# Order of the feed-forward rows around the output statistics in a fused RWKV-6 and FP4 kernel

### What does this kernel compute?

```python
def attn(x):                              # x: (4, 1024, 256) after the norm; 4 heads of 64
    dxa = shift(x) - x
    lora_h = tanh((x + dxa * miu_x) @ A_lora).reshape(b, t, 5, -1)
    miu = lambda_ + einsum('btfi,fic->fbtc', lora_h, B_lora)
    w_in, k_in, v_in, r_in, g_in = x[None] + dxa[None] * miu
    k, v, r, g = k_in @ Wk.T, v_in @ Wv.T, r_in @ Wr.T, silu(g_in @ Wg.T)
    w = td_miu + tanh(w_in @ td_A) @ td_B
    # per head: y_t = r_t @ (S + u * k_t^T v_t);  S = diag(exp(-exp(w_t))) S + k_t^T v_t
    y = wkv6(r, k, v, w, u)
    yn = (y - mean(y)) * rsqrt(var(y) + eps) * gamma + beta     # over the 64 of a head
    return yn * g @ Wo.T

def ffn(x):                               # weights (704, 256), (704, 256), (256, 704)
    def fp4_linear(x, w):
        return fp4(x) @ fp4(w).T          # fp4: blocks of 16 scaled by their maximum / 6, rounded to 0, 0.5, 1, 1.5, 2, 3, 4, 6
    h = silu(fp4_linear(x, w_gate)) * fp4_linear(x, w_up)
    return fp4_linear(h, w_down)

xn = layernorm(x)
out = x + attn(xn) + ffn(xn)
```

### What does the change do?

In a front, VectorE takes unit 4's product and row 0's addition before the output statistics, and GpSimd scales row 2 before it adds stream V. In chunk 0 the two groups of down-weight transposes and their copies move from behind the levels to between levels 2 and 3 and between levels 4 and 5. In `finish` all three engines take units 5 to 7 interleaved with rows 1 to 3 in another order. The magnitudes of the weights (bfloat16) are kept in the buffer `sg`, in place of a buffer of their own.

```diff
         hv = sb("hv", [P, 4, NB, BLOCK + 1])
         hmg = sb("hmg", [P, I], BF16)
-        wmg = sb("wmg", [P, 2, PIECE], BF16)
         hsc = sb("hsc", [P, 2, 2, 2 * NB])
...
         def row_blocks(b):
             return row_padded(b)[:, :, 0:BLOCK]
+
+        def weight_binades(n):
+            return blocked(sg[:].rearrange("p u c -> p (u c)").bitcast(BF16)[:, (n % 2) * PIECE:(n % 2 + 1) * PIECE])
         def weight_values(n):
...
                 gate_up(step, 4)
                 down(step, 0)
+                gate_up(step, 5)
                 hidden_transposes(step, 1)
-                down(step, 1)
-                gate_up(step, 5)
                 gate_up(step, 6)
                 gate_up(step, 7)
+                down(step, 1)
+                y_transposes(step)
                 hidden_transposes(step, 2)
-                y_transposes(step)
                 down(step, 2)
                 hidden_transposes(step, 3)
...
                 if tail:
                     down(step - 1, 3)
+                else:
+                    weight_transposes(GU_GROUPS)
                 level(step, 3)
                 gate_up(step, 1)
                 level(step, 4)
+                if not tail:
+                    weight_transposes(GU_GROUPS + 1)
                 gate_up(step, 2)
                 level(step, 5)
...
                 up(3)
                 if not tail:
-                    weight_transposes(GU_GROUPS)
-                    weight_transposes(GU_GROUPS + 1)
                     pe.wait_ge(s_wev, len(weight_groups))
...
                 if n >= 2:
                     act.wait_ge(s_wq, n - 1)
-                act.activation(blocked(wmg[:, n % 2]), weight_values(n), ACT.Abs, scale=HALF_STEP).then_inc(s_wabs, 1)
+                act.activation(weight_binades(n), weight_values(n), ACT.Abs, scale=HALF_STEP).then_inc(s_wabs, 1)
             def head_abs(step):
...
                 hidden(step, 0)
                 silu(step, 4)
+                silu(step, 5)
                 hidden(step, 1)
-                silu(step, 5)
+                silu(step, 6)
                 hidden_abs(step, 2)
-                silu(step, 6)
                 silu(step, 7)
                 hidden_abs(step, 3)
+                affine(step)
                 hidden(step, 2)
-                affine(step)
                 hidden(step, 3)
             def levels(step, more=True, tail=True):
                 silu(step, 0)
+                if not tail:
+                    weight_copy(GU_GROUPS)
                 silu(step, 1)
                 keep_block(step, 4)
+                if not tail:
+                    weight_copy(GU_GROUPS + 1)
                 silu(step, 2)
                 if not tail:
...
                 keep_far(step)
                 last_keys(step)
-                if not tail:
-                    weight_copy(GU_GROUPS)
-                    weight_copy(GU_GROUPS + 1)
                 if more:
                     head_xnt(step + 1)
...
             def weight_round(n):
                 v.wait_ge(s_wabs, n + 1)
-                round_to_grid(weight_values(n), blocked(wmg[:, n % 2])).then_inc(s_wq, 1)
+                round_to_grid(weight_values(n), weight_binades(n)).then_inc(s_wq, 1)
             def combine(st, o, count, eps, sign=1):
...
                 v.wait_ge(s_habs, before(step, 4) + b + 1)
                 round_to_grid(row_blocks(b), blocked(hmg[:])).then_inc(s_hqn, 1)
-
-            def ffn_row(step, b):
-                ffn_product(step, 2 * b)
-                ffn_product(step, 2 * b + 1)
-                ffn_scale(step, b)
-                ffn_round(step, b)
             def add_down(step, b):
...
                 y_bonus(prev)
                 shift_mix(step)
-                y_stats(prev)
                 ffn_product(prev, 4)
                 add_down(prev, 0)
+                y_stats(prev)
                 add_state(prev)
                 if step + 1 < CHUNKS:
...
             def finish(step):
                 y_bonus(step)
+                ffn_product(step, 4)
                 y_stats(step)
-                ffn_product(step, 4)
                 add_down(step, 0)
                 ffn_product(step, 5)
+                ffn_scale(step, 2)
+                ffn_product(step, 6)
+                ffn_round(step, 2)
+                ffn_product(step, 7)
                 add_down(step, 1)
-                ffn_scale(step, 2)
-                ffn_round(step, 2)
-                ffn_row(step, 3)
+                ffn_scale(step, 3)
                 gated(step)
+                ffn_round(step, 3)
                 add_down(step, 2)
                 add_attention(step)
...
                 add_x_decay(step)
                 add_x(step, K_MIX, 1)
+                scale_hidden(prev, 2)
                 add_x(step, V_MIX, 2)
-                scale_hidden(prev, 2)
                 add_x(step, R_MIX, 3)
                 head_scale(step)
```

### Where does the old version spend its time?

How to read it: one execution, slowest core, us unless ns; L and a number is a source line. 1 busy time by engine, 2 the same in 40 slices (tenths; PEclk the granted TensorE clock), 3 DMA queues, 4 the chain that set the end, 5 groups by cost and what they waited for, 6 DMA issues and landing times. The chain is left out here.

```text
span 740.2 us, 16483 instructions
## 1 busy us (share of the span) xinstructions
PE 640.9 (87%) x7002; PEld 472.6 (64%) x7002; DVE 571.4 (77%) x919; ACT 309.1 (42%) x554; POOL 265.3 (36%) x160
## 2 busy tenths in 40 slices
PE   0468568999989998999989998999899998999776
PEld 0124557577856686568846686568757785568664
DVE  1479875987889789887889788887888775977733
ACT  1214263352726344442727254443626263522412
POOL 2154123730363315531264216431273124441320
PEclk9969898999999999999999999999999998999989
DMA  6300000000000000010000100000000000000000
GB/s 194 128 0 1 2 2 1 1 28 19 16 0 1 30 31 1 1 29 31 2 0 1 31 31 1 1 28 32 2 0 1 2 31 1 1 0 32 1 1 28
DMA packets 14088, 13.80 MB, mean 19 GB/s; under 512 B 2048, under 2 KB 13760, under 8 KB 14016
## 3 DMA queue, kind: packets, MB, share of 16 engines
q1 hardware_dynamic: 14016, 12.76, 5.2%
HBM read 8.56 MB, written 4.19 MB: 17 GB/s over the span
## 5 line engine op out<-in xcount | busy, mean ns | idle before, releaser
L1338 POOL TENSOR_TENSOR xx<-xx,xnt 128x1024 f32<-128x1024 f32 x32 | 80.0, 2499 | 87.0 <-DVE xx L1024 87.0
L383 PE MATMUL ft<-wdn,raw 128*128 128x256 f32 (+1 forms) x384 | 99.2, 401 | 3.6 <-ACT raw L765 3.6
L1344 POOL TENSOR_TENSOR raw<-hv,hsc 128x704 f32<-128x704 f32 x32 | 44.4, 1387 | 151.1 <-DVE hv L947 151.1
L350 PE MATMUL gu<-wgu_hi,xqt_hi 128*128 128x352 f32 x256 | 92.9, 363 | 5.7 <-DVE hv L1039 5.7
L341 PE MATMUL pair<-xx,wproj 128*128 128x512 f32 x192 | 88.7, 612 | 2.9 <-POOL xx L1338 2.9
L383 PEld LDWEIGHTS ft<-wdn,raw 128*128 128x128 f32 (+1 forms) x384 | 70.7, 195 | 28.1 <-issue 15.9
L350 PE MATMUL gu<-wgu_hi,xqt_lo 128*128 128x352 f32 x256 | 83.6, 327 | 0.0
L350 PE MATMUL gu<-wgu_lo,xqt_hi 128*128 128x352 f32 x256 | 83.5, 326 | 0.0
L1096 DVE TENSOR_TENSOR rk_all<-rk_all,dt 128x1024 f32<-128x1024 f32 x48 | 58.8, 1226 | 23.4 <-PE pair L419 23.1
L738 ACT ACTIVATE sg<-gu 128x352 f32<-128x352 f32 x64 | 29.7, 464 | 98.9 <-PE gu L350 97.4
L341 PEld LDWEIGHTS pair<-xx,wproj 128*128 128x128 f32 x192 | 36.6, 196 | 50.3 <-issue 50.3
(11 more groups left out here) (147 smaller groups left out, 1288.3 us busy)
## 6 DMA issues: line engine op xcount, KB each, us to landing
xl<-in_x SPq DMA_DIRECT2D x8, 512.0 KB, 3.7
out<-raw SPq DMA_DIRECT2D x8, 512.0 KB, 2.8
raw<-in_w_gu SPq DMA_DIRECT2D x1, 1408.0 KB, 9.9
wproj<-in_w_proj SPq DMA_DIRECT2D x1, 1280.0 KB, 6.8
raw<-in_w_dn SPq DMA_DIRECT2D x1, 704.0 KB, 10.0
wblora<-in_b_lora SPq DMA_DIRECT2D x10, 32.0 KB, 1.7
walora<-in_w_lora SPq DMA_DIRECT2D x1, 160.0 KB, 3.0
wtdb<-in_td_b SPq DMA_DIRECT2D x2, 64.0 KB, 2.2
```

Source lines behind the costliest of these rows:

```text
L350: mm = pe.matmul(gu[:, part * 512:part * 512 + HI], xs[:, k, b * L:(b + 1) * L], ws[:, k, c0:c0 + HI], start=(n == 0), stop=(n == len(term ...
L383: mm = pe.matmul(dn, hxt[0:w, t, :], wdn[0:w, t, :], start=(t == 0), stop=(t == KT - 1))
L1338: pool.tensor_tensor(x3, x3, xnt0, ALU.add).then_inc(s_xx, 1)
L1344: pool.tensor_tensor(blocked(hx[:, b % 2, :]), row_blocks(b), bcast(hsc[:, b % 2, 0, :], BLOCK), ALU.mult).then_inc(s_hx, 1)
```

### What were the times without the change?

| | |
|---|---|
| time, median of 3 runs | 741.96 us (741.83 to 742.58) |
| the profiled execution: time, span | 742.02 us, 740.2 us |
| TensorE matmul busy (PE) | 640.9 us, 87% |
| TensorE weight load busy (PEld) | 472.6 us, 64% |
| VectorE busy (DVE) | 571.4 us, 77% |
| ScalarE busy (ACT) | 309.1 us, 42% |
| GpSimd busy (POOL) | 265.3 us, 36% |
| PE busy within 200 to 290 us | 83.88 of 90 us |
| PE busy within 650 to 740 us | 73.92 of 90 us |
| granted TensorE clock, mean of the span | 0.954 of full speed |

### What was predicted before the run?

TensorE, busy for 87% of the span, was taken to set the pace through most of the run; removing its waits gives 16 + 4 + 8 = 28 us, so 742 - 28 = 714 us, with 705 to 726 us holding it 8 times in 10.

### Faster or slower?

New time over old: 0.9724, so faster.

| | before | after |
|---|---|---|
| median | 742.18 us (741.83 to 742.58, 4 runs) | 722.02 us (721.22 to 723.29, 4 runs) |
| ratio to before, 95% interval | | 0.9724 (0.9699 to 0.9750) |
| span of the profiled execution | 740.2 us | 719.4 us |

The change took 20.2 us off the median; the two profiled executions differ by 20.8 us. VectorE's output sum starts once per chunk and cuts both spans into stages; the stages are differences of its start times in the two timelines.

A forecast was written before the change was run, and what follows sets the result against it.

The forecast's parts named there:

- 16 us from the fronts: Fronts of seven chunks: reordering on VectorE and GpSimd removes TensorE waits, taken as 2.3 us per front, 16 us in all.
- 4 us from chunk 0: Chunk 0: down-weight transposes spread over the levels hide their waits, including 3.62 us for ScalarE's copy; 4 us.
- 8 us from the last part: Last part: interleaving units 5 to 7 with rows 1 and 2 fills most of 9.31 us of waits; 8 us.
- The wait ahead of row 1's transposes: Middle chunk's front: TensorE's 2.36 us wait for VectorE's addition of down row 0, behind sixteen statistics instructions, should go.
- between 1.68 us (VectorE's limit) and 2.36 + 1.16 = 3.52 us: Gain per front, from VectorE's idle time up to both TensorE waits, before rows 1's and 2's transposes; 2.3 us taken.
- VectorE's idle time of 1.68 us ahead of unit 5: Middle chunk's front: the most VectorE can bring forward after the reordering, its next idle time before unit 5's product.
- row 2's earlier scaling: GpSimd in fronts: scaling row 2 before stream V's addition should shrink its 2.75 us second rounding and 1.16 us transposes wait.
- The strongest way to the other side: Fronts: later statistics delay GpSimd's centring, and stream V its projection, 2 us more per front than freed; 756 us; slower 0.04.
- the wait ahead of row 2's transposes: Middle chunk's front: TensorE's 1.16 us idle after row 2's slow second rounding on VectorE, expected to shrink.

### Why was the prediction right or wrong?

The time forecast was 714 us with 705 to 726 us; 722.02 us was measured, 20.2 us faster than before. The total lies in the range, but the parts do not match: the forecast had 16 us from the fronts, 4 us from chunk 0 and 8 us from the last part, and the traces give 4.2, 7.8 and 8.8 us. That the total came within the range is partly luck. The fronts fell short by 12 us; chunk 0 gave twice its term, and of what the last chunk's front and the last part gave, 6.4 us are shorter matmuls, which the forecast did not count.

**Main cause.** The gain comes from the two ends of the run and the last chunk's front (7.8 + 8.8 + 5.6 us). Put back alone, the down-weight transposes cost 8.0 us (730.06 us) and the order of the last part 7.3 us (729.35 us). In the fronts of chunks 1 to 6, where most was expected, the new order gained nothing (492.20 us for 490.78 us), because TensorE's wait moved to the decay stream's matmuls and its clock fell behind it: in chunk 2 the idle time fell from 4.54 to 3.10 us, and the same 878 matmuls grew from 77.67 to 79.00 us. With the statistics of the next chunk's input moved behind the work that the decay stream needs from VectorE, the same kernel took 701.72 us, with the full clock in those fronts.

**The wait ahead of row 1's transposes: right, but it moved.** The forecast was that TensorE's wait of 2.36 us for VectorE's addition of row 0 goes when that addition is taken before the output statistics. It did go. In chunk 2 TensorE finished the down matmuls of row 1 at 14.7 us after the output sum (the first instruction of a front on VectorE) instead of 18.7 us, and then stood 1.94 + 0.55 us idle for the decay stream. VectorE works with one gap of 0.25 us from the output sum to stream W: sum, shift, unit 4, row 0's addition, output statistics, state, and 5.7 us for the next chunk's input statistics, and only then unit 5 and the stream.

**The step that failed: "between 1.68 us (VectorE's limit) and 2.36 + 1.16 = 3.52 us" per front.** In place of that gain chunks 1 to 6 took 1.4 us more together, counted from output sum to output sum. The forecast took VectorE's idle time of 1.68 us ahead of unit 5 as what it could bring forward. Unit 5 came only 0.8 us earlier (14.1 us after the output sum for 14.9 us) and stream W 1.2 us earlier (14.6 for 15.8 us). Part of the idle time was spent on a new wait for row 0's down matmuls (0.25 us), and part on longer stalls: two statistics instructions on 128 x 4 elements took 1.76 and 1.88 us (1.30 and 1.80 us before), where others of that group took 0.15 to 0.17 us. Each of the two ended within 0.05 us of one of GpSimd's two passes over the output (1.91 and 1.90 us). The stalls are over 3 of the 5.7 us of statistics, and no run separates them from the statistics' own length.

The Trainium skill's page "SBUF — State Buffer" (section "SBUF: two separate sides") says that VectorE, in an instruction with two SBUF inputs or in a two-port mode, and GpSimd share a pair of ports that one instruction holds to its end while the other side is blocked. The trace agrees: 1.76 and 1.88 us for 0.17 us.

**What the sum left out: TensorE's clock.** Over the 8 us that hold the end of the wait and what follows it, the granted clock was 0.57 of full speed, against 1.00 in the stretches to either side. Before the change it fell behind the wait of 2.36 us as well, but less: over the whole of chunk 2 it was 0.98 before and 0.96 after. Projection K, partly at the low level, took 5.19 us for 3.67 us before, and stream V's mix 2.07 us for 1.13 us. So the 4.0 us that TensorE was ahead at the end of row 1's down matmuls had become 1.3 us behind by the end of projection K (26.1 us after the output sum for 24.9 us). The gain from row 2's earlier scaling then only covered that: its transposes began 28.2 us after the output sum in both kernels. That fits what putting GpSimd's order back alone cost: no more than 0.8 us (722.82 us).

The Trainium skill's page "TensorE: Matmul & The Clock Gate" (section "HAM oscillation — how this bites in real kernels") describes loops in which a wait that comes back in every iteration sends TensorE to its lower clock every time. In these fronts the trace agrees, with 0.57 behind the wait; but with VectorE's old order put back, a wait of 2.36 us was followed by the fall in chunk 2, and one of 2.35 us in chunk 3 was not.

**GpSimd's queue as the holder: ruled out.** The strongest way to the other side was that the later output statistics delay GpSimd's centring and through it the decay stream, at 756 us. (That figure left out the 12 us that the same forecast gave to chunk 0 and the last part; with them it is 744 us.) The statistics did delay the centring, by 1.1 us in chunk 2, but with GpSimd's power step for the next chunk's input moved out of the way of the decay stream, GpSimd stood 1.51 us idle for VectorE, and the time stayed at 722.46 us. What GpSimd adds to the wait, as far as the traces show, is the two long statistics instructions beside its passes.

**VectorE's order in the fronts was a loss as made.** Put back alone, it gave 711.68 us, 10.3 us less. With the old order and GpSimd's new one, chunks 1 to 6 took 481.03 us, 9.75 us less than before the change, although the wait of 2.36 us stood there again. The two reorderings are not additive: with the old VectorE order, chunks 1 to 6 gain 9.75 / 6 = 1.6 us each from GpSimd's new order, and with the new one the whole run gains at most 0.8 us. Of the 1.6 us, about 1.1 us are the wait ahead of row 2's transposes, as forecast (TensorE's idle time in chunk 2 is 3.38 us for 4.54 us before). The rest is that the clock did not fall in some of the chunks; that this comes of GpSimd's order is not shown. Only chunk 7, which has no next chunk and so no input statistics, shows the forecast's mechanism. Of its 5.6 us, 2.6 us are idle time (2.43 us for 5.01 us), within the forecast's 1.68 to 3.52 us for a front; the other 3.0 us are its 868 matmuls at a granted clock of 1.00 for 0.96. With VectorE's old order it took 80.55 us for 77.70 us.

**Chunk 0 and the last part: right, chunk 0 too small.** Chunk 0 was sized by its one wait of 3.62 us, for ScalarE's copy ahead of the second group of down-weight transposes. The recurrence behind them came 5.47 us earlier, since the transposes (1.85 us) and the second wait (0.73 us) left the end of the levels as well. It then ran in 1.97 us at a granted clock of 1.00, for 3.68 us at 0.50 behind that stop. In the last part 8 us were forecast, all from waits, and 8.81 us measured; of these, 5.4 us are idle time (9.86 us for 15.24 us), and 3.4 us are shorter matmuls (26.37 us for 29.80 us, at a granted clock of 0.88 for 0.85), so its size owes something to luck.

**Open.** Why the clock falls behind one wait of a given length and not behind the next of the same length was not settled. What each is worth can be read from the busy time: of the 3.47 us that moving the input statistics freed in chunk 2, 2.61 us are shorter matmuls at the full clock and 0.86 us less idle time.

### What carries over to other kernels?

An engine's idle time ahead of one instruction bounds what it can bring forward only if its other instructions do not grow; follow the freed time to the next wait of the bottleneck engine, through every engine that stands between, before counting it. When a reordering removes a wait and the stage is no shorter, look for the new wait and for the granted clock behind it, and test what stands in front of that wait by moving it away: here, moving the next chunk's input statistics behind the normalising turned 722.02 into 701.72 us. Reorderings that meet at one engine are not additive, so put each back by itself before keeping the set.

### What did the runs show of the hardware that was not expected?

A stop of TensorE can cost more than its length: the fall of the clock alone separated two successive chunks of one kernel, with waits of 2.36 and 2.35 us and 3.38 us of idle time each, by 1.68 us (80.94 and 79.26 us). A VectorE instruction on four elements per partition took up to 1.88 us for 0.17 us beside a GpSimd pass over 1,024 elements, so a short statistics sequence can take as long as the GpSimd work next to it.
